# A group-normed, head-wise token-statistics attention block on one core: the first two images get an order of their own, and each image is stored whole

## The chip, the cores and the metric

The kernel runs on one core of one Trainium2 chip. The metric is device microseconds (us) of one execution; the kernel before takes 877.57 us, the median of 3 runs (877.54 to 877.68). The engines are TensorE (PE, with its weight loads PEld), VectorE (DVE), ScalarE (ACT), GpSimd (POOL) and SyncE (SP), which here issues most of the DMA transfers.

## The reference

For each of 32 images x[b] of 384 channels by 1024 pixels (32x32), in float32:

```python
xn   = group_norm(x, 32 groups of 12 channels, eps 1e-5)
w    = Wqkv @ xn                                   # [384, 1024], 12 heads of 32 channels
s    = sum over a head's channels of (w / norm(w over the pixels))**2       # [12, 1024]
Pi   = softmax over the heads of s * temp
dots = sum over the pixels of (Pi / (sum Pi + 1e-8)) * w*w                  # one number a channel
u    = -(w * Pi) / (1 + dots)
y    = x + Wout @ u + b
```

## The kernel before

A tile is 128 partitions (channels) by 1024 pixels, and an image is three tiles. Both products are done in float32 accuracy by splitting each operand into a high part (`XH`, `W1H`, `UH`, `W2H`) and the small remainder (`XL`, `W1L`, `UL`, `W2L`): high by high, low weight by high data, and high weight by low data. So one output tile is nine terms (three kinds by three input tiles k), a term is two matmuls of 512 columns, and a product is 27 terms. Both products write the same three tiles of PSUM, `acc`.

An image goes through these steps.

- SP loads it into one of four slots of `X` (`load`).
- DVE takes its statistics (`group_stats`, L656). They are written to DRAM and read back by group (`write_stats`, `gather_stats`), DVE aggregates them (L683), ACT makes a first value of the inverse root (`group_seeds`, L367 and L369), and DVE refines it into scale and shift (`group_norm`, L690 to L699). Image 0 alone gets its groups' means and variances by two small matmuls (L487, L492) instead of by DRAM.
- ACT writes `XN` (L416) and `XH` (L427), the normed image in float32 and rounded. POOL subtracts them into `XL` (L349). For image 0 DVE makes `XN` and `XL` (L706, L714).
- PE does the first product (L498 from `first_product`). ACT squares the result into `WS` and keeps a copy in `WV` (`square_w` L399, `keep_w` L408).
- DVE turns the sums of squares into weights (`head_sum_weights`, L723 to L729), and PE sums the squares over each head (`head_sums`, L579). DVE does the softmax, with the exponentials on ACT (L738 to L758, L433). `PIT`, the result, goes to DRAM and comes back spread over the channels as `PIB` (`spread_pi` on SP).
- DVE takes the dots (L769), four small steps, and scales the kept tiles (`weigh`, L795). ACT rounds them into `UH` (L389) and DVE subtracts the rest into `UL` (L841).
- PE does the second product, DVE adds bias and x (`finish`, L849), and SP stores each of the three tiles by itself (`store`, L293).

The engines run in software pipeline, each with a hand-written `step(i)`: PE does the first product of image i and then the second product of image i - 1, with the head sums of image i after that product's first six terms. Images 0 and 1 run through the same `step` as all others (`pipeline(..., 0, B)`), images 2 to 29 in a loop of four, and the end is written out. The last image has its own order: `last_product` takes the input tiles k in the outer loop, so that PE can begin with `UH` of tile 0, and `attend_last` does one tile's dots, small steps and weighing before the next tile's. SP takes its issues in the written order, so a load of image i + 2 stands behind the stores of image i - 2 and waits for their landing.

Some idle matmuls on a tile of ones (`idle_turns`, L481) stand where PE would otherwise stand still.

## Time and profile before

| what | value |
|---|---|
| median of 3 runs | 877.57 us (877.54 to 877.68) |
| the profiled execution | 877.32 us |
| its span, first to last instruction | 875.4 us |
| PE busy | 855.1 us (98%) |
| DVE busy | 746.8 us (85%) |
| ACT busy | 528.0 us (60%) |
| POOL busy | 225.5 us (26%) |
| DMA | 158.47 MB, mean 181 GB/s |
| chain that ended last | PE 93%, DVE 3%, DMA 2% |

Time lies almost everywhere on PE. The slices of PE's busy share read 9 tenths from the third to the last but one, so what PE does not fill is in the first two slices (some 44 us) and in the last. The granted clock of TensorE falls below full speed in the first two slices only.

### The profile page before, as it was taken

The page shows a single profiled execution, that of the slowest core. Times are in us where ns is not written, and L with a number is a line of the kernel's source. Part 1 is how long each engine was busy: PE and PEld are TensorE (multiplying, and loading weights), DVE is VectorE, ACT ScalarE, POOL GpSimd, SP SyncE. Part 2 cuts the span into 40 slices and gives each one's busy share as a digit, 9 for nine tenths or more (in the row PEclk, how much of TensorE's full clock was granted, in tenths as well). Part 3 has the DMA queues.
Part 4 walks back from the last instruction along what each step waited for, and adds up shares of the span by engine and source line. Part 5 has one row for each costly group of instructions (what it writes and reads, how often), then busy time and mean ns, then how long its engine had stood idle before and what let it go on. Part 6 is the DMA issues. An engine that isn't in the chain of part 4 may idle for free.

```text
span 875.4 us, 14196 instructions
## 1 busy us (share of the span) xinstructions
PE 855.1 (98%) x4298; PEld 682.2 (78%) x4298; DVE 746.8 (85%) x1377; ACT 528.0 (60%) x676; POOL 225.5 (26%) x101
## 2 busy tenths in 40 slices
PE   6799999999999999999999999999999999999996
PEld 6577787777787777787777787777787777787785
DVE  7598888898888898888889888898888889888767
ACT  3575556676555676555676555677555677555631
POOL 1321233321233331233331133331133331133300
PEclk9899999999999999999999999999999999999999
DMA  7316655446655445665445665545664545664424
GB/s 279 113 42 220 225 167 192 149 178 215 224 185 192 144 176 201 224 198 179 155 170 196 224 204 173 164 171 187 224 218 159 176 160 187 222 224 153 132 74 165
DMA packets 54996, 158.47 MB, mean 181 GB/s; under 512 B 21442, under 2 KB 25794, under 8 KB 51010
## 3 DMA queue, kind: packets, MB, share of 16 engines
q1 hardware_dynamic: 46192, 155.48, 51.9%
q10 hardware_dynamic: 8786, 2.77, 1.3%
q8 instruction: 9, 0.15, 0.1%
q14 instruction: 9, 0.07, 0.0%
HBM read 105.70 MB, written 52.53 MB: 181 GB/s over the span
## 4 chain that ended last, share of the span: by engine, by line
PE 93%; DVE 3%; DMA 2%; issue 1%; ACT 1%; SPq 0%; DVEq 0%; ACTq 0%
PE acc L498 87%; PE scores L579 5%; DMA PIB<-pi 1%; DMA bias<-in_L_conv_out_b 1%; DVE WS L769 1%; DVE stats L656 0%; PE acc L481 0%; DVE XL L714 0%; DVE UL L841 0%; DMA pi<-PIT 0%; DVE WV L812 0%; DVE W2L L630 0%; DVE W1L L630 0%; ACT WV L408 0%; DVE XN L706 0%
## 5 line engine op out<-in xcount | busy, mean ns | idle before, releaser
L349 POOL TENSOR_TENSOR XL<-XN,XH 128x1024 fp32r<-128x1024 f32 x93 | 222.5, 2409 | 589.8 <-ACT XH L427 589.8
L399 ACT ACTIVATE WS<-acc 128x1024 f32<-128x1024 f32 x96 | 97.9, 1020 | 227.4 <-PE acc L498 213.2
L498 PE MATMUL acc<-XH,W1H 128*128 128x512 f32 x576 | 179.1, 392 | 3.9 <-ACT XH L427 3.7
L498 PE MATMUL acc<-UH,W2H 128*128 128x512 f32 x576 | 178.1, 390 | 2.6 <-ACT UH L389 2.5
L498 PE MATMUL acc<-XH,W1L 128*128 128x512 f32 x576 | 178.4, 391 | 0.0
L498 PE MATMUL acc<-UH,W2L 128*128 128x512 f32 x576 | 177.8, 390 | 0.0
L849 DVE SCALAR_TENSOR_TENSOR X<-acc,bias,X 128x1024 f32<-128x1024 f32 x95 | 118.8, 1276 | 38.0 <-PE acc L498 38.0
L498 PE MATMUL acc<-UL,W2H 128*128 128x512 f32 x576 | 149.9, 396 | 0.0
L769 DVE CUSTOM_DVE_ANT_0 WS<-PIB,WS 128x1024 f32<-128x1024 f32 x96 | 117.3, 1223 | 36.5 <-DMA PIB<-pi 35.8
L498 PE MATMUL acc<-XL,W1H 128*128 128x512 f32 x576 | 147.2, 391 | 0.2 <-DVE XL L714 0.2
L389 ACT ACTIVATE UH<-WV 128x1024 fp32r<-128x1024 f32 x96 | 98.1, 1054 | 78.3 <-DVE WV L795 61.2
L498 PEld LDWEIGHTS acc<-UL,W2H 128*128 128x128 f32 x576 | 105.7, 188 | 33.4 <-issue 12.8
L498 PEld LDWEIGHTS acc<-XH,W1H 128*128 128x128 f32 x576 | 108.3, 189 | 28.0 <-issue 2.8
L498 PEld LDWEIGHTS acc<-UH,W2H 128*128 128x128 f32 x576 | 107.9, 188 | 26.3 <-ACT UH L389 3.6
L498 PEld LDWEIGHTS acc<-XL,W1H 128*128 128x128 f32 x576 | 108.8, 189 | 23.2 <-DVE XL L714 0.6
L498 PEld LDWEIGHTS acc<-XH,W1L 128*128 128x128 f32 x576 | 108.7, 189 | 22.8
L498 PEld LDWEIGHTS acc<-UH,W2L 128*128 128x128 f32 x576 | 108.2, 188 | 22.8
L656 DVE BATCH_NORM_STATS2 stats<-X 128x6 f32<-128x512 f32 x192 | 119.7, 679 | 2.5 <-DMA X<-in_x 2.5
L427 ACT ACTIVATE XH<-X,norm 128x1024 fp32r<-128x1024 f32 x96 | 118.1, 1232 | 0.0
L795 DVE SCALAR_TENSOR_TENSOR WV<-WV,dots,PIB 128x1024 f32<-128x1024 f32 x93 | 114.0, 1281 | 1.1
L416 ACT ACTIVATE XN<-X,norm 128x1024 f32<-128x1024 f32 x93 | 114.8, 1235 | 0.0
L841 DVE TENSOR_TENSOR UL<-WV,UH 128x1024 fp32r<-128x1024 f32 x96 | 114.4, 1220 | 0.0
(84 smaller groups left out, 439.9 us busy)
## 6 DMA issues: line engine op xcount, KB each, us to landing
PIB<-pi SPq DMA_DIRECT2D x96, 528.0 KB, 6.1
out_y<-X SPq DMA_DIRECT2D x95, 512.0 KB, 7.4
X<-in_x SPq DMA_DIRECT2D x31, 1536.0 KB, 6.3
gathered<-stats_rows ACTq DMA_DIRECT2D x30, 72.0 KB, 6.7
pi<-PIT SPq DMA_DIRECT2D x96, 16.5 KB
X<-in_x SPq DMA_DIRECT2D x3, 512.0 KB, 4.6
WV<-in_L_conv_qkv_w SPq DMA_DIRECT2D x1, 576.0 KB, 6.7
WS<-in_L_conv_out_w SPq DMA_DIRECT2D x1, 576.0 KB, 7.6
```

The source lines that it names most:

```text
L349: pool.tensor_tensor(XL[:, t, :], XN[:, t, :], XH[:, t, :].bitcast(F32), ALU.subtract).then_inc(xl_done, 1)
L389: act.activation(UH[:, t, :], w_tile(j, t), ACT.Copy).then_inc(uh_done, 1)
L399: act.activation(square_tile(i, t), acc[:, t, :], ACT.Square, accum_out=sumsq[:, t:t + 1]).then_inc(squared, 1)
L416: act.activation(XN[:, t, :], x_tile(j, t), ACT.Identity, bias=shift_j, scale=rstd_j).then_inc(xn_done, 1)
L427: act.activation(XH[:, t, :], x_tile(j, t), ACT.Identity, bias=shift_j, scale=rstd_j).then_inc(xh_done, 1)
L498: last = pe.matmul(out[:, h * BANK:(h + 1) * BANK], w[:, k, m * P:(m + 1) * P], r[:, k, h * BANK:(h + 1) * BANK], start=(n == 0 and k == 0 ...
L579: last = pe.matmul(scores[q * QUAD:(q + 1) * QUAD, 0:N // QUADS], headsum[:, t, :], block_q, start=(t == 0), stop=(t == T - 1))
L656: last = dve.bn_stats(stats[:, t * HALVES + h, :], x_tile(j, t)[:, h * BANK:(h + 1) * BANK])
L769: dve.tensor_tensor_reduce(in_blocks(square_tile(j, t)), PIB[:, t, :, 0:QUAD], in_blocks(square_tile(j, t)), 1.0, 0.0, ALU.mult, ALU.add, ...
L795: dve.scalar_tensor_tensor(in_blocks(w_tile(j, t)), in_blocks(w_tile(j, t)), dots[:, 3, t:t + 1], PIB[:, t, :, 0:QUAD], ALU.mult, ALU.mult ...
L841: dve.tensor_tensor(UL[:, t, :], w_tile(j, t), UH[:, t, :].bitcast(F32), ALU.subtract).then_inc(ul_done[t], 1)
L849: dve.scalar_tensor_tensor(x_tile(j, t), acc[:, t, :], bias[:, t:t + 1], x_tile(j, t), ALU.add, ALU.add).then_inc(y_done, 1)
```

## The change

The first two images no longer run through `step`. Each engine has a written order for them, and `pipeline` starts at image 2.

- PE: the transposes of the second weight stand inside the first product of image 0, behind that product's first six terms, instead of ahead of it. The terms of `XL` of the first two images are put behind the terms of other output tiles (`opening_product`). Between terms stand the small matmuls for the norms of images 1 and 2, which now get group means by matmul as image 0 does (`group_means`, `group_variances`); image 3 is the first by DRAM. The head sums of image 0 stand inside the first product of image 1, those of image 1 ahead of the second product of image 0, and that product runs by input tile k (`product_by_k`, the old `last_product`).
- DVE: `XH` of image 1 is made by DVE (`x_hi`, a one-source instruction as `normalise`), `XN` of it by ACT. `XL` of the third tile of image 0 and all of `W2L` go to POOL. Image 0 is attended tile by tile (`attend_tile`), and the weights for the head sums of image 1 stand after its first tile. The softmax of image 1 stands ahead of the three `UL` of image 0. The statistics of image 3 are spread over the gaps.
- ACT: an order of its own for the first two images, and three more copies of the negated second weight (`minus_w2`, for POOL, which reads no PSUM).
- POOL: `XL` of image 2 waits for DVE's weighing (first tile) and for DVE's last `UL` (the other two).
- SP: for every image but the last there is one store of 1.5 MB behind the third `finish`, in place of three of 512 KB. The last image is still stored in parts.

The diff, cut to what the text speaks of:

```diff
-IDLE_TURNS = (6, 3, 1, 15)
+IDLE_TURNS = (6, 4, 8, 15)
...
-            def store(j, t):
-                if has(j):
-                    sp.wait_ge(y_done, j.counts(T, t + 1))
-                    sp.dma_start(j.of(y_img)[:, t * N:(t + 1) * N], x_tile(j, t)).then_inc(y_stored, 16)
...
+            def store(j):
+                if has(j):
+                    sp.wait_ge(y_done, j.counts(T, T))
+                    sp.dma_start(j.of(y_img), X[:, j.slot, :]).then_inc(y_stored, 16)
...
+            step(FIRST)
+            step(FIRST + 1)
+            write_stats(sp, FIRST + BY_MATMUL)
+            gather_stats(sp, FIRST + BY_MATMUL)
+            pipeline(sp, step, 2, B)
...
+            pool.tensor_tensor(XL[:, T - 1, :], XN[:, T - 1, :], XH[:, T - 1, :].bitcast(F32),
+                               ALU.subtract).then_inc(xl_done, 1)
+            for k in range(T):
+                pool.wait_ge(w2_copied, k + 1)
+                pool.tensor_tensor(W2L[:, k, :], minus_w2[:, k, :], W2H[:, k, :].bitcast(F32),
+                                   ALU.subtract).then_inc(w2_lo, 1)
+            step(FIRST)
+            pool.wait_ge(tile_step, tile_steps(FIRST, T - 1, TILE_STEPS))
+            x_lo(FIRST + 2, 0)
+            pool.wait_ge(ul_done[T - 1], 1)
+            x_lo(FIRST + 2, 1)
+            x_lo(FIRST + 2, 2)
+            pipeline(pool, step, 2, B)
...
+            def first_steps():
+
+                zero, one, two = FIRST, FIRST + 1, FIRST + 2
+                square_w(zero, 0)
+                keep_w(zero, 0)
+                group_seeds(one)
+                square_w(zero, 1)
+                square_w(zero, 2)
+                keep_w(zero, 1)
+                normalise(one, 0)
+                keep_w(zero, 2)
+                exponentials(zero)
+                normalise(one, 1)
+                normalise(one, 2)
+                square_w(one, 0)
+                group_seeds(two)
...
+            opening_product(FIRST, [(0, hi), (1, hi), (0, lo), (2, hi), (1, lo), (2, lo)],
+                            {(0, hi, 2): [turn_w2],
+                             (0, lo, 2): [lambda: pe.wait_ge(w2_copied, T)],
+                             (2, hi, 0): [lambda: group_means(FIRST + 1)],
+                             (2, hi, 2): [lambda: group_variances(FIRST + 1)]})
+            opening_product(FIRST + 1, [(0, hi), (1, hi), (2, hi), (0, lo), (1, lo), (2, lo)],
+                            {(0, hi, 1): [lambda: head_sums(FIRST)],
+                             (0, lo, 1): [lambda: group_means(FIRST + 2)],
+                             (1, lo, 0): [lambda: group_variances(FIRST + 2)]})
+            pe.wait_ge(gn_step, (FIRST + 2).counts(GN_STEPS, GN_AGGREGATED))
+            idle_turns(small[:, P:2 * P], IDLE_TURNS[2])
+            head_sums(FIRST + 1)
+            pe.wait_ge(w2_lo, T)
+            product_by_k(FIRST)
+            pipeline(pe, step, 2, B)
...
+            one, two, three = FIRST + 1, FIRST + 2, FIRST + BY_MATMUL
...
+            for t in range(T):
+                x_hi(one, t)
+            head_sum_weights(FIRST)
+            softmax_shift(FIRST)
+            softmax_divide(FIRST)
+            group_stats(two, range(T))
+            part_moments(two)
+            dve.wait_ge(mm_gn, two.counts(MM_VARIANCES, MM_AGGREGATED))
+            group_stats(three, [0])
+            part_spreads(two)
+            moments_kept(two)
+            group_stats(three, [1])
+            group_norm(two)
+            attend_tile(FIRST, 0)
+            head_sum_weights(one)
+            attend_tile(FIRST, 1)
+            attend_tile(FIRST, 2)
+            dve.memset(wait_cell[:], 0.0).then_inc(u_step, U_STEPS - T)
+            softmax_shift(one)
+            softmax_divide(one)
+            for t in range(T):
+                u_lo(FIRST, t)
+            finish(FIRST, 0)
+            finish(FIRST, 1)
+            group_stats(three, [2])
+            pipeline(dve, step, 2, B)
```

On PE, where the first product of image 0 begins, this stood in a row before (`WS` is the second weight to be turned, `ones` the idle matmuls):

```order
L475 MATMUL scores<-identity,WS 128x128 x3
L475 MATMUL small<-identity,WS 128x128 x3
L475 MATMUL acc<-identity,WS 128x128 x3
L481 MATMUL acc<-ones 128x128
L498 MATMUL acc<-XH,W1H 128x512 x2
L498 MATMUL acc<-XH,W1L 128x512 x2
```

and this stands there now:

```order
L580 MATMUL acc<-XH,W1H 128x512 x2
L580 MATMUL acc<-XH,W1L 128x512 x2
L557 MATMUL scores<-identity,WS 128x128 x3
L557 MATMUL small<-identity,WS 128x128 x3
L557 MATMUL acc<-identity,WS 128x128 x3
L580 MATMUL acc<-XH,W1H 128x512 x2
```

The nine transposes moved from ahead of the product to behind the terms of its first output tile (of the six terms in front of them the last two are shown).

On DVE, from the last `XL` of image 0 on, this stood in a row before (`gathered` is the statistics of image 1 back from DRAM):

```order
L714 TENSOR_TENSOR XL<-XN,XH 128x1024 x3
L656 BN_STATS stats<-X 128x6 x6
L630 SCALAR_TENSOR_TENSOR W2L<-scores,W2H 128x384
L630 SCALAR_TENSOR_TENSOR W2L<-small,W2H 128x384
L630 SCALAR_TENSOR_TENSOR W2L<-acc,W2H 128x384
L909 TENSOR_TENSOR head_temp<-head_mask,temp_o 128x96
L682 MEMSET wait_cell 128x1
L683 BN_AGGR group_mv<-gathered 128x2
L723 TENSOR_SCALAR inv<-sumsq 128x3
L724 RECIPROCAL inv<-inv 128x3
L729 TENSOR_TENSOR headsum<-head_temp,inv 128x96
L690 TENSOR_SCALAR scaled<-group_mv,seed 128x1
```

and this stands there now (`part_mv`, `offset` and `spread` are the norm of image 1 by matmul; the weights of the head sums, `inv` and `headsum`, follow behind the last row):

```order
L832 TENSOR_TENSOR XL<-XN,XH 128x1024 x2
L767 BN_STATS stats<-X 128x6 x6
L774 BN_AGGR part_mv<-stats 128x2
L1028 TENSOR_TENSOR head_temp<-head_mask,temp_o 128x96
L779 TENSOR_SCALAR offset<-small,part_mv 128x1
L781 TENSOR_SCALAR spread<-offset,part_mv 128x1
L787 COPY group_mv<-small 128x2
L801 TENSOR_SCALAR scaled<-group_mv,seed 128x1
L803 TENSOR_SCALAR residue<-scaled,seed 128x1
L808 TENSOR_SCALAR norm<-residue,seed 128x1
L810 TENSOR_SCALAR norm<-group_mv,norm 128x1
L826 TENSOR_SCALAR XH<-X,norm 128x1024 x3
```

The three `W2L` left DVE, the norm of image 1 stands ahead of the head sums' weights of image 0 instead of behind them, and three `XH` came in between.

On DVE, where image 0 is attended, this stands now (before, the three dots, one set of small steps and the three weighings stood behind one another, and the softmax of image 1 behind the `UL`):

```order
L925 SCALAR_TENSOR_TENSOR dots<-pi_tot,dots 128x1
L928 SCALAR_TENSOR_TENSOR WV<-WV,dots,PIB 128x1024
L1050 MEMSET wait_cell 128x1
L856 STREAM_TRANSPOSE scores<-scores 128x256
L857 TENSOR_REDUCE smax<-scores 128x8
L858 TENSOR_TENSOR SE<-scores,smax 128x96
L868 TENSOR_REDUCE ssum<-scores 128x8
L869 RECIPROCAL srec<-ssum 128x8
L870 TENSOR_TENSOR scores<-scores,srec 128x8x12
L875 STREAM_TRANSPOSE PIT<-scores 128x3x32
L876 TENSOR_REDUCE PIT<-PIT 128x3
L957 TENSOR_TENSOR UL<-WV,UH 128x1024 x3
```

The softmax of image 1 moved ahead of the three `UL` of image 0 on which the end of image 0's second product waits.

## Rows read from the trace of the kernel before

**Rows 1.** Busy time by stretch: us, busy (instructions) by engine, granted clock, DMA.

```profile
25.00:45.00 20.00, 14.22 (x66) 9.81 (x66) 9.41 (x27) 12.18 (x16) 7.08 (x3) 0.83 0.25 83
```

**Rows 2.** Timeline (start, us, engine, line), PE: first terms of images 2 and 15, then UH.

```profile
66.89 0.62 PE L498 MATMUL acc<-XH,W1H 128*128 128x512 f32 x2
...
407.10 0.62 PE L498 MATMUL acc<-XH,W1H 128*128 128x512 f32 x2
...
419.34 0.62 PE L498 MATMUL acc<-UH,W2H 128*128 128x512 f32 x2
```

**Rows 3.** Timeline, the opening around image 0's first product, PE, DVE and ACT.

```profile
13.13 1.48 DVE L630 SCALAR_TENSOR_TENSOR W1L<-acc,W1H 128x384 fp32r<-128x384 f32 x3
...
13.25 3.51 ACT L427 ACTIVATE XH<-X,norm 128x1024 fp32r<-128x1024 f32 x3
...
13.86 0.85 PE L475 MATMUL scores<-identity,WS 128*128 128x128 f32 x3
...
14.53 2.25 DVE L706 TENSOR_SCALAR XN<-X,norm 128x1024 f32<-128x1024 f32 x3
...
15.78 0.61 PE L481 MATMUL acc<-ones 128*128 128x128 f32 x2
...
16.69 3.49 DVE L714 TENSOR_TENSOR XL<-XN,XH 128x1024 fp32r<-128x1024 f32 x3
...
20.10 3.65 DVE L656 BATCH_NORM_STATS2 stats<-X 128x6 f32<-128x512 f32 x6
```

**Rows 4.** Timeline, image 0's norm by matmul: mean, offset, copy of the moments, shift.

```profile
9.77 0.42 PE L487 MATMUL small<-part_mv,group_mean 128*128 128x1 f32 x2
...
10.23 0.22 DVE L668 TENSOR_SCALAR offset<-small,part_mv 128x1 f32<-128x1 f32 x1 [1.08 <-PE small L487]
...
11.44 0.16 DVE L676 COPY group_mv<-small 128x2 f32<-128x2 f32 x1
...
13.00 0.21 DVE L699 TENSOR_SCALAR norm<-group_mv,norm 128x1 f32<-128x1 f32 x1
```

**Rows 5.** Timeline, the last image's head sums and softmax, and DVE's next instruction.

```profile
840.61 1.50 PE L579 MATMUL scores<-WS,headsum 128*32 128x256 f32 x24
...
842.17 0.47 DVE L738 STREAM_TRANSPOSE scores<-scores 128x256 f32<-128x256 f32 x1 [1.23 <-PE scores L579]
...
844.86 1.27 DVE L849 SCALAR_TENSOR_TENSOR X<-acc,bias,X 128x1024 f32<-128x1024 f32 x1
```

**Rows 6.** Timeline, image 0: head sums' weights and head sums, end of softmax, first dots.

```profile
30.79 0.17 DVE L723 TENSOR_SCALAR inv<-sumsq 128x3 f32<-128x3 f32 x1 [1.20 <-ACT WS L399]
...
31.51 1.50 PE L579 MATMUL scores<-WS,headsum 128*32 128x256 f32 x24 [1.91 <-DVE headsum L729]
...
36.57 0.25 DVE L758 TENSOR_REDUCE PIT<-PIT 128x3 f32<-128x96 f32 x1
...
43.34 1.23 DVE L769 CUSTOM_DVE_ANT_0 WS<-PIB,WS 128x1024 f32<-128x1024 f32 x1 [4.14 <-DMA PIB<-pi]
```

**Rows 7.** Timeline, DVE: dots of two tiles of the last image, attended by tile.

```profile
853.11 1.22 DVE L769 CUSTOM_DVE_ANT_0 WS<-PIB,WS 128x1024 f32<-128x1024 f32 x1
...
856.28 1.22 DVE L769 CUSTOM_DVE_ANT_0 WS<-PIB,WS 128x1024 f32<-128x1024 f32 x1
```

**Rows 8.** Page, costliest groups: out<-in, count, busy, mean ns, idle before.

```profile
L349 POOL TENSOR_TENSOR XL<-XN,XH 128x1024 fp32r<-128x1024 f32 x93 | 222.5, 2409 | 589.8 <-ACT XH L427 589.8
...
L769 DVE CUSTOM_DVE_ANT_0 WS<-PIB,WS 128x1024 f32<-128x1024 f32 x96 | 117.3, 1223 | 36.5 <-DMA PIB<-pi 35.8
```

**Rows 9.** Page, DMA issues: count, KB each, median us from issue to landing.

```profile
X<-in_x SPq DMA_DIRECT2D x31, 1536.0 KB, 6.3
...
stats_rows<-stats SPq DMA_DIRECT2D x1, 18.0 KB, 2.7
```

**Rows 10.** Timeline, a steady step: load issue of image i + 2, first statistics of it.

```profile
416.22 0.35 SPq L280 DMA_DIRECT2D X<-in_x  x1
...
423.65 1.28 DVE L656 BATCH_NORM_STATS2 stats<-X 128x6 f32<-128x512 f32 x2
```

408 lines of the change are left out of this document (231 added, 177 removed).

## The prediction, made before the changed kernel ran

> **What bounds the kernel now.** I read the slices of the page first: PE is full but for the first two slices and the last. Then the timeline of a steady step. PE's step begins at 66.89 for image 2 and at 407.10 for image 15 [rows 2], 340.21 us for 13 images, 26.17 each. A first product of 27 terms takes 419.34 - 407.10 = 12.24, so a term takes 0.453. Two products and the 1.50 of head sums [rows 5] make 25.98 of the 26.17: a steady step is PE alone, and what frees another engine there is worth nothing. The time to be had lies ahead of image 2. Of the 20 us from 25 to 45, PE worked 14.22, at a mean granted clock of 0.83 [rows 1]. The figure to forecast is therefore when image 2's first term starts: 66.89 before.
>
> The changed opening is worked out below as a chain in the clock of the trace of before; until 14.6 nothing differs on PE's way.
>
> **The change part by part.**
>
> *W2's transposes behind six terms.* The product needs W1L, ready at 13.13 + 1.48 = 14.61, and the XH of ACT, one each 3.51 / 3 = 1.17: ready at 14.4, 15.6 and 16.76 [rows 3]. So its first six terms start at 14.66 and end, the last two behind the third XH, at 17.72. The nine transposes and waits took 15.78 - 13.86 = 1.92: 19.64. Six terms (2.72) 22.36, three terms of XL (1.36) 23.72, two more 24.63. Hidden below: two XL on DVE by 19.0, the third on POOL (2.41 each [rows 8]) by 21.5; image 1's statistics, 3.65, by 22.7. ACT's three extra copies lie in its wait for the product.
>
> *Norm of image 1 by matmul.* Image 0's mean matmul to DVE's next step is 10.23 - 9.77 = 0.46 [rows 4]. The mean costs PE some 0.3, four terms 1.81, then the variances: DVE copies them 0.46 later, at 27.2. From copy to shift took 13.21 - 11.44 = 1.77: 29.0. PE fills this with the two last XL groups, 2.72, to 29.8.
>
> *XH of image 1 on DVE.* No row shows this instruction with a rounded (fp32r) output. Nearest are XN, the same instruction with a float32 output, 2.25 for three, and XL, fp32r with two inputs, 3.49 for three [rows 3]. It reads one tensor and two scalars as XN does, so I take 2.25: first tile 29.75, last 31.2. The upper end puts 1.24 more on the chain; a gain below XN has no reason.
>
> The trace shows one-source float32 at 0.75 a tile and two-source at 1.16 [rows 3]. The Trainium skill, "VectorE: DVE Perf Modes", section on mode 2×_2P, has fp32 one-source operations from SBUF to SBUF at two results a clock, two-source ones at one. Read as a rule of width, it gives 2.25 for fp32r too; read for float32 alone, 3.49, and the time would be that of rival 1.
>
> *Head sums and softmax of image 0.* From the weights' first instruction to the head sums it was 31.51 - 30.79 = 0.72 [rows 6]: 31.92. PE, with four terms of image 1 done by 31.6, waits 0.3, where before it stood for 1.91. From head sums to DVE's next instruction it was 844.86 - 840.61 = 4.25 [rows 5]: 36.2.
>
> *Image 2's norm on DVE.* Ten statistics at 3.65 / 6 = 0.61 are 6.1. The small steps took 13.21 - 9.77 = 3.44 in image 0 [rows 4]; ACT's and part of PE's lie beneath statistics here, so I take 2.4 (between 1.4 and 3.4): 44.7. Two covers are thin. PE reaches image 2's variances at 31.95 + 1.5 + 18 terms (8.16) + 0.3 = 41.9, DVE's spread is ready about 42.0. The third XL of image 1, on POOL behind ACT's XN (one before the exponentials, two after), is ready near 40.8 and wanted at 41.0. Each microsecond that either is late goes into the chain. PIB is no cover to fear: 6.8 after PIT [rows 6], 42.8.
>
> *Attention by tile, softmax of image 1 ahead of UL.* A tile takes 856.28 - 853.11 = 3.17 [rows 7]: 47.9. Image 1's head-sum weights, 0.7: 48.6. Two more tiles: 54.9. DVE's softmax is 844.86 - 842.17 = 2.69 [rows 5], with the exponentials some 0.1 late behind the last UH: 57.7. Three UL as three XL, 3.49 [rows 3]: 61.2. PE has the head sums and the 18 UH terms behind it by then, and has seven UL terms left, 3.17 and 0.05: 64.4. So image 2 starts at 64.4 instead of 66.89, 2.5 sooner. What is late next is DVE, busy without a gap from 36 to 61; PE stands still some 2 us ahead of image 1's head sums and about 2 more waiting for UL.
>
> *POOL's new work* is off the chain: three W2L of 384 columns, even at 2.41 each [rows 8], end at 28.7 and XL of image 1 can't begin before 33.
>
> *Whole stores.* In a steady step they change neither PE nor, by the bytes, DMA. DVE waited 35.8 in all for PIB [rows 8], behind which two stores were queued; now PIB has the queue to itself. Once it costs: the first store stands behind SP's write and gather of image 3's statistics, written when DVE has made them (65.7). With 2.7 for the write [rows 9] and 0.6 of issue the store goes out at 69 or later, lands as a load of its size does, 6.3 later, and load 4, again 6.3, lands near 81.7 (83 with the write queued behind others). DVE asks 423.65 - 407.10 = 16.55 into the step [rows 10], at 81.0. So DVE stands 0.7 to 2.0 once, and image 2's softmax, its PIB and image 3's head sums come that much later. The cost to PE is between 0 and 2.0; I take 0.3, as the earlier PIB takes up most of it.
>
> The sum: 2.5 - 0.3 = 2.2. The profiled execution took 877.32, of that the span is 875.4 and 1.9 lies around it. It would take 875.1, its median 877.57 - 2.2 = 875.4. The tail keeps its own order; its one change, store 30 as a whole, is issued some 20 us ahead of the end.
>
> **The rivals.**
>
> 1. *XH on DVE runs at the two-source rate.* For: no row has fp32r with one source. Against: rows 3 as read above. The chain has 1.24 more: gain 1.0, 876.6.
> 2. *The clock falls.* Before, the mean granted clock was 0.83 in a stretch in which PE was idle for 5.8 of 20 us [rows 1]; now PE stands still before image 1's head sums. The clock lost there is 20 x 0.17 = 3.4, that is 6.8 at half speed (1.2 instead of 2.4 GHz). From 48.6 that reaches 55.4: six terms instead of twelve are done then, the other twelve end at 61.0, and nine UL terms follow: 65.1. That is 0.7 off the gain: 876.1. Against: eight idle turns stand ahead of the gap.
> 3. *Slower: the whole store lands late in every step.* The store is issued at about the same place as the third store before; a load asked for more than 16.55 - 6.3 = 10.25 into the step makes DVE wait in every step. Before, it went out 416.22 - 407.10 = 9.12 into it [rows 10]. So from 1.1 more than before each further half microsecond costs up to 28 steps x 0.5 = 14: 889.5. For: 1.5 MB instead of 512 KB behind the third finish. Against: a load of the same bytes takes 6.3 [rows 9], and no other store is in flight with it.
> 4. *The order gives nothing*: one of the thin covers (XL of image 1, the variances, the gather of image 3) is 2 us or more late, and image 2 starts where it did: 877.5.
>
> **How the numbers follow.** The forecast 0.60, rival 1 0.15, rival 2 0.12, rival 3 0.06, rival 4 0.07. About 0.2%, 1.75 us, is what a measurement of this kernel can tell from no change: faster is below 875.8. The forecast case spreads by the bound of the small steps (1.0) and of load 4 (-0.3 to 1.7), from 874.3 to 876.4, some four fifths of it below 875.8; rival 2 gives a third of its chance to faster. Faster 0.53, same 0.40, slower 0.07. The range of 8 in 10 takes in the forecast's low end and rivals 1 and 2 with small additions: 874.2 to 877.2.
>
> **What would show it.** In the trace after: image 0's first terms at 14.7; XH of image 1 on DVE in 2.2 to 2.3 for three; head sums of image 0 near 31.9 and PIT near 36; DVE without a gap to the third UL near 61.2; image 2's first term near 64.4; DVE's wait for X of image 4 of 0.7 to 2.0; steps of 26.17 after it. Wrong are: three XH in 3.5; half clock after 48; any steady step longer than 26.17; or a first term of image 2 later than 66.

## The result and the profile after

The changed kernel takes 873.76 us (median, 873.38 to 873.94) against 877.57 (877.41 to 878.12 in the same comparison); the ratio is 0.9957, with a 95% interval of 0.9945 to 0.9968. That is 3.8 us faster; 2.2 had been forecast, and 873.76 lies 0.4 below the lower end of the range. The profiled execution took 873.38 us, with a span of 871.5.

Stretches of the timeline of the changed kernel, in the columns of [rows 1] (stretch, its length, busy time of PE, PEld, DVE, ACT and POOL, granted clock, DMA share, GB/s):

```profile
25.00:45.00 20.00, 20.00 (x113) 15.61 (x112) 15.09 (x40) 12.66 (x22) 7.18 (x3) 1.00 0.29 94
45.00:65.00 20.00, 17.14 (x92) 12.41 (x91) 18.07 (x39) 12.08 (x14) 7.16 (x3) 1.00 0.26 83
```

PE is full from 25 to 45, where it worked 14.22 of 20 before at a granted clock of 0.83. What it still misses lies between 45 and 65, and the granted clock is full there too.

Timeline of PE in the changed kernel (start, us, engine, line): image 0's first six terms, W2's transposes, the next term; then the head sums of image 1, and the first terms of image 2 and of the last image, which answer to [rows 2, 3]:

```profile
14.24 1.22 PE L580 MATMUL acc<-XH,W1H 128*128 128x512 f32 x2 [0.18 <-DVE W1L L741]
15.26 0.91 PE L580 MATMUL acc<-XH,W1L 128*128 128x512 f32 x2
16.01 0.63 PE L580 MATMUL acc<-XH,W1H 128*128 128x512 f32 x2
16.48 0.62 PE L580 MATMUL acc<-XH,W1L 128*128 128x512 f32 x2
...
17.86 0.49 PE L557 MATMUL scores<-identity,WS 128*128 128x128 f32 x3
18.19 0.49 PE L557 MATMUL small<-identity,WS 128*128 128x128 f32 x3
...
18.77 0.71 PE L580 MATMUL acc<-XH,W1H 128*128 128x512 f32 x2
...
47.55 1.50 PE L672 MATMUL scores<-WS,headsum 128*32 128x256 f32 x24 [1.92 <-DVE headsum L847]
...
63.30 0.62 PE L580 MATMUL acc<-XH,W1H 128*128 128x512 f32 x2
...
821.72 0.62 PE L580 MATMUL acc<-XH,W1H 128*128 128x512 f32 x2
```

Image 2 starts at 63.30 instead of 66.89, 3.59 sooner (2.5 forecast). From there to the last image are 29 steps, 821.72 - 63.30 = 758.42, 26.15 each; before it was 758.66, because one step (images 4 to 5) took 26.37. The tail is as it was. So nearly the whole gain is made before image 2, and the last 0.2 is one long step less. These are single executions: in the three other profiled runs with the old opening image 2 starts at 66.28 to 66.50, in four others with the new one at 62.75 to 63.32, so a difference of half a microsecond there can be scatter.

In the opening two things moved against each other. The nine transposes, which took 1.92 in the old place, take 18.77 - 17.86 = 0.91 in the new one. The first terms became slower in exchange: they follow each other at 1.02 and 0.75 and only then at 0.47.

Timeline of DVE in the changed kernel: XH of image 1, softmax of image 0, first dots, the three UL:

```profile
28.02 2.26 DVE L826 TENSOR_SCALAR XH<-X,norm 128x1024 fp32r<-128x1024 f32 x3
...
32.58 0.47 DVE L856 STREAM_TRANSPOSE scores<-scores 128x256 f32<-128x256 f32 x1 [1.62 <-PE scores L672]
...
43.65 1.23 DVE L884 CUSTOM_DVE_ANT_0 WS<-PIB,WS 128x1024 f32<-128x1024 f32 x1
...
56.45 3.49 DVE L957 TENSOR_TENSOR UL<-WV,UH 128x1024 fp32r<-128x1024 f32 x3
```

XH as fp32r took 2.26 for three, as taken. Each later place is 1.1 to 1.3 ahead of the forecast clock, by what the opening gained: first dots 43.65 for 44.7, end of UL 59.94 for 61.2.

The page of the changed kernel, its rows for the dots and for the transfers, which answer to [rows 8, 9]:

```profile
L884 DVE CUSTOM_DVE_ANT_0 WS<-PIB,WS 128x1024 f32<-128x1024 f32 x96 | 115.3, 1222 | 9.1 <-DMA PIB<-pi 7.8
...
q14 instruction: 40, 0.33, 0.1%
...
PIB<-pi SPq DMA_DIRECT2D x96, 528.0 KB, 5.2
...
out_y<-X SPq DMA_DIRECT2D x31, 1536.0 KB, 6.3
```

VectorE's waits for PIB fell from 35.8 to 7.8 us, PIB's landing from 6.1 to 5.2. The line of queue 14 (packets, MB) looks harmless; before, it had 9 packets. The experiments below turn on it.

Timeline of SP and then of DVE in the changed kernel: statistics of image 3, store 0, load 4, first statistics of image 4:

```profile
64.65 0.33 SPq L272 DMA_DIRECT2D stats_rows<-stats  x1
66.18 0.52 SPq L280 DMA_DIRECT2D gathered<-stats_rows  x1
67.07 0.37 SPq L316 DMA_DIRECT2D out_y<-X  x1
72.40 0.37 SPq L303 DMA_DIRECT2D X<-in_x  x1
```

```profile
80.15 1.28 DVE L767 BATCH_NORM_STATS2 stats<-X 128x6 f32<-128x512 f32 x2
```

The store landed within 5.3, the load left at 72.40, and the first statistics of image 4 have no wait in front of them. Load 4 cost nothing.

### The profile page after: what moved, and what is told of

It is laid out like the page before. It is cut to its first block, busy times and chain, and to the rows that moved or that the text cites. A ratio compares the mean times of both kernels' runs of the same rounds, so it can differ in the third digit from the quotient of the medians.

```text
span 871.5 us, 14048 instructions
## 1 busy us (share of the span) xinstructions
PE 855.4 (98%) x4322; PEld 682.3 (78%) x4322; DVE 748.8 (86%) x1389; ACT 526.5 (60%) x676; POOL 230.9 (26%) x105
## 4 chain that ended last, share of the span: by engine, by line
PE 95%; DVE 3%; issue 1%; DMA 1%; ACT 0%; DVEq 0%; ACTq 0%
PE acc L580 89%; PE scores L672 5%; DVE WS L884 1%; DMA bias<-in_L_conv_out_b 1%; DVE WV L928 0%; PE acc L563 0%; DVE UL L957 0%; ACT UH L438 0%; DVE W1L L741 0%; DVE stats L767 0%; PE acc L557 0%; DVE dots L923 0%; DVE dots L925 0%; DVE dots L921 0%; PE small L574 0%
## 5 line engine op out<-in xcount | busy, mean ns | idle before, releaser
L884 DVE CUSTOM_DVE_ANT_0 WS<-PIB,WS 128x1024 f32<-128x1024 f32 x96 | 115.3, 1222 | 9.1 <-DMA PIB<-pi 7.8
L476 ACT ACTIVATE XH<-X,norm 128x1024 fp32r<-128x1024 f32 x93 | 114.5, 1233 | 0.0
L910 DVE SCALAR_TENSOR_TENSOR WV<-WV,dots,PIB 128x1024 f32<-128x1024 f32 x90 | 110.3, 1281 | 1.1
```

The source lines that it names most:

```text
L476: act.activation(XH[:, t, :], x_tile(j, t), ACT.Identity, bias=shift_j, scale=rstd_j).then_inc(xh_done, 1)
L884: dve.tensor_tensor_reduce(in_blocks(square_tile(j, t)), PIB[:, t, :, 0:QUAD], in_blocks(square_tile(j, t)), 1.0, 0.0, ALU.mult, ALU.add, ...
L910: dve.scalar_tensor_tensor(in_blocks(w_tile(j, t)), in_blocks(w_tile(j, t)), dots[:, 3, t:t + 1], PIB[:, t, :, 0:QUAD], ALU.mult, ALU.mult ...
```

## The experiments

All on the chip. Times are medians; "in the loop" is the time from image 2's first term to the last image's, 29 steps, 758.4 at 26.15 each; "packets" are the instruction packets of queue 14 in the page. The kernel before was measured again beside each group of runs, with medians of 876.86 to 877.57, so medians of different groups can differ by 0.7 for that alone. The ratios take this out, and 0.001 in a ratio is 0.9 us.

| run | time (range) | ratio to before (95%) | image 2's first term | in the loop | packets |
|---|---|---|---|---|---|
| before | 877.57 | 1 | 66.89 | 758.66 | 9 |
| after | 873.76 (873.38 to 873.94) | 0.9957 (0.9945 to 0.9968) | 63.30 | 758.42 | 40 |
| a_three_stores | 875.94 (875.16 to 878.77) | 0.9993 (0.9984 to 1.0002) | 62.83 | 761.37 | 40 |
| b_whole_stores | 877.20 (876.69 to 877.83) | 0.9999 (0.9990 to 1.0009) | 66.28 | 758.44 | 9 |
| a_w2_first | 872.88 (872.66 to 873.13) | 0.9952 (0.9939 to 0.9966) | 62.56 | 758.44 | 40 |
| a_warm | 872.27 (872.26 to 872.76) | 0.9946 (0.9933 to 0.9960) | 62.18 | 758.44 | 40 |
| a_three_short | 879.69 (878.46 to 882.69) | 1.0036 (1.0024 to 1.0049) | 63.32 | 764.34 | 40 |
| b_long | 877.72 (877.09 to 878.22) | 1.0009 (1.0001 to 1.0018) | 66.29 | 758.44 | 10 |
| a_idle0 | 873.87 (873.48 to 874.44) | 0.9965 (0.9952 to 0.9977) | 63.66 | 758.44 | 40 |
| a_all_three | 871.49 (870.39 to 873.29) | 0.9943 (0.9930 to 0.9956) | 59.78 | 759.00 | 40 |
| a_three_pad_act | 875.63 (874.66 to 877.57) | 0.9987 (0.9978 to 0.9996) | 62.75 | 760.32 | 40 |
| a_three_pad_dve | 876.14 (875.38 to 876.64) | 0.9989 (0.9980 to 0.9998) | 65.55 | 758.69 | 10 |
| a_pool_free | 882.32 (881.64 to 882.90) | 1.0059 (1.0045 to 1.0072) | 71.36 | 758.45 | 40 |
| a_weights_behind | 881.81 (880.41 to 882.46) | 1.0048 (1.0034 to 1.0061) | 71.52 | 758.45 | 40 |
| b_moved | 879.71 (878.09 to 880.57) | 1.0025 (1.0016 to 1.0034) | 66.50 | 762.43 | 40 |
| a_three_moved | 874.18 (872.91 to 876.46) | 0.9968 (0.9955 to 0.9980) | 63.05 | 758.90 | 10 |
| a_warm_w2 | 871.72 (871.47 to 873.00) | 0.9938 (0.9926 to 0.9951) | 61.62 | 758.45 | 40 |
| a_xh_act | 878.16 (876.50 to 880.38) | 1.0008 (0.9999 to 1.0017) | 66.67 | 759.93 | 40 |

**The stores: a_three_stores and b_whole_stores.** The theory at this point was that the gain is the opening's alone; the rival, that the whole stores carry part of it. One run takes them away from the changed kernel, one gives them to the kernel before.

```diff
-                store(i - 2)
+                store(i - 2, 2)
...
                 spread_pi(i)
+                store(i - 1, 0)
+                store(i - 1, 1)
```

> The changed kernel with the three stores of 512 KB per image put back. Theory (all of the gain is made ahead of image 2, the stores are worth nothing): 873.8, within 0.3 of the changed kernel, steps of 26.15, and DVE waits for PIB again as before (some 36 us in all instead of 7.8). Rival (the whole store carries a part of what the forecast lacked, 1.6): slower than the changed kernel by 0.5 to 1.6, and steps longer than 26.15.

> The kernel before with one store per image and nothing else changed. Theory: 877.6, as before within 0.3; DVE's wait for PIB falls from 35.8 to some 10 us and the time does not move, since PE bounds the step. Rival: faster by 0.5 to 1.6.

The two answers don't fit either theory alone. In the old order whole stores are worth nothing (877.20); taken out of the new order they cost 2.2 by the medians and 3.2 by the ratios (0.9993 against 0.9957). The opening is not where they act: image 2 starts at 62.83. The loop is: 761.37 instead of 758.42, in long steps of 26.2 to 26.6.

**W2's transposes and PE's pace at the start: a_w2_first and a_warm.**

```diff
+            turn_w2()
             pe.wait_ge(weights_lo, T)
             opening_product(FIRST, [(0, hi), (1, hi), (0, lo), (2, hi), (1, lo), (2, lo)],
-                            {(0, hi, 2): [turn_w2],
-                             (0, lo, 2): [lambda: pe.wait_ge(w2_copied, T)],
+                            {(0, lo, 2): [lambda: pe.wait_ge(w2_copied, T)],
```

a_w2_first also has three idle turns ahead of the product, as the kernel before, instead of four. And a_warm:

```diff
-            pe.wait_ge(consts_loaded, 32)
             pe.wait_ge(ones_set, 1)
+            idle_turns(acc[:, T - 1, 0:P], 10)
+            pe.wait_ge(consts_loaded, 32)
```

> The changed kernel with the nine transposes of W2 ahead of image 0's first product again. By the prediction's own prices (1.92 for them in either place, terms at 0.453) the product would start at 15.4 instead of 14.2 with all XH but the last there, and everything behind it would come 1.1 sooner: 872.7. By what the trace after shows (PE works at half its later rate until about 16: the transposes cost 1.92 ahead of the product but 0.91 behind it, and the first terms then cost 0.91 and 0.75 instead of 0.47), both ends are nearly equal: six terms end at 18.5 against 18.77 for terms and transposes: 0.2 sooner, 873.6.

> The changed kernel with ten more idle turns on PE, from about 1 us on, ahead of its wait for the bias. Theory (PE reaches its full rate about 9.6 us after its first matmul, 15.7 in the trace after with a first matmul at 6.1): full rate from about 11; image 0's terms take 0.46 each from the first on and are held by the third XH alone, so they end 0.56 sooner, and image 2's first term comes at 62.7 instead of 63.3: 873.2. Rival (the rate rises by the clock time since the launch or by the kind of matmul): first term of 1.02 as before, 873.8.

Timeline of PE in a_w2_first: the transposes, then the first and the seventh term of image 0:

```profile
13.32 0.85 PE L557 MATMUL scores<-identity,WS 128*128 128x128 f32 x3
13.96 0.85 PE L557 MATMUL small<-identity,WS 128*128 128x128 f32 x3
...
15.10 0.85 PE L580 MATMUL acc<-XH,W1H 128*128 128x512 f32 x2
...
18.09 0.61 PE L580 MATMUL acc<-XH,W1H 128*128 128x512 f32 x2
```

Timeline of PE in a_warm: its first work, six transposes of W1, image 0's first terms:

```profile
1.06 4.59 PE L563 MATMUL acc<-ones 128*128 128x128 f32 x20 [1.06 <-DVE gn_eps L736]
...
10.08 0.93 PE L557 MATMUL acc<-identity,WV 128*128 128x128 f32 x6
...
13.51 0.73 PE L580 MATMUL acc<-XH,W1H 128*128 128x512 f32 x2 [1.61 <-DVE W1L L742]
14.08 0.62 PE L580 MATMUL acc<-XH,W1L 128*128 128x512 f32 x2
```

Ahead of the product, three transposes follow the next three after 0.64, behind it after 0.33: the same work at half the pace. In one trace the pace goes with the place in time, not with the transposes. In a_w2_first the transposes use up the slow stretch, half of it in the wait for W1L, and the seventh term starts at 18.09 instead of 18.77. So this step of the change shows no gain over the old place, and probably lost a little: a_w2_first is 0.9 faster by the medians (872.88 for 873.76) and 0.4 by the ratios, whose intervals overlap. By the medians it lies near the 872.7 expected from the prediction's prices, by the ratios at 873.3, between that and the 873.6 expected from the slow stretch. The traces can't settle it, as the seventh term starts anywhere from 18.09 to 18.77 in profiled runs that have the transposes where the change put them.

In a_warm PE works from 1.06 on; six transposes take 0.93 instead of 1.52, the first terms follow each other at 0.57 and 0.46, and image 2 starts 1.12 sooner. The time is 1.5 lower by the medians (872.27) and 1.0 by the ratios, whose intervals overlap. The theory had the full rate from about 11 and 873.2; the twelve idle turns from 6.25 on already take 1.60 instead of 2.93. An early start is not the whole cause of the pace, though. All three kernels with idle turns from 1.06 on were at full pace by about 10 (0.92 or 0.93 for that row). Of the fifteen other traces, all with PE's first work between 5.87 and 6.52, twelve have the six transposes in 1.52, and three have them in 0.91 or 0.92, as this row of PE in a_xh_act (its first work is at 6.02) shows; the other two are b_long and b_moved:

```profile
10.57 0.91 PE L559 MATMUL acc<-identity,WV 128*128 128x128 f32 x6
```

What decides the pace without the early work, no run shows. The granted-clock column reads 1.00 in 6 to 10 and in 12 to 16 of a_w2_first and of a_warm, that is its upper level of 2.4 GHz; here the spacing of the rows shows what the column does not. In the kernel before it is the same: the page's clock row reads 9 in the first slice, where the transposes ran at half pace [rows 3], and 8 in the second alone.

**What lengthens the steps: a_three_short and b_long.** The packets of queue 14 suggested that the changed program's loop is read again in each turn (a turn is four images). The changed loop has four register instructions more on ScalarE and three more on VectorE. a_three_short removes them from a_three_stores, b_long puts them into the kernel before.

```diff
-                    dve.wait_ge(stats_gathered, j.counts(16, 16 - 16 * BY_MATMUL))
+                    dve.wait_ge(stats_gathered, j.counts(16))
...
+            dve.memset(wait_cell[0:P // 2], 0.0).then_inc(stats_written, 16 * (BY_MATMUL - 1))
+            dve.memset(wait_cell[P // 2:P], 0.0).then_inc(stats_gathered, 16 * (BY_MATMUL - 1))
```

> The changed kernel with three stores of 512 KB an image (which ran 875.94), and with its loop as long as the loop before: two semaphores of the statistics are raised once at the start, so that the loop's waits on them need no register instruction of their own (four fewer on ScalarE and three on VectorE in a turn of four images). Theory one: with these seven instructions the loop of the changed program is read from memory again in every turn (40 instruction packets on queue 14, 9 before), and one packet of 8 KB lies between the writes of pi and the reads of PIB in one step of four (at 479.8, where the third PIB is issued 0.6 late); with three stores no step has room for that. Then this kernel shows 9 packets, all steps at 26.15 but one or two, and 873.5 to 874.3. Theory two: the new opening itself leaves the loop at the edge, whatever its instructions: 875.9 again, with steps of up to 26.6.

> The kernel before, with nothing changed but the values of three waits on the statistics (the two semaphores are raised by 64 at the start and the waits by as much), which gives its loop four register instructions more on ScalarE and three on VectorE in a turn, as the changed kernel has. Theory one (instructions read again in every turn, harmless only beside whole stores): about 40 instruction packets on queue 14, steps of 26.3 to 26.6 in one or two of every four, and 879 to 880.5. Theory two (the opening alone makes the difference, or where the loop's code lies): 877.2 to 877.6 as the kernel before.

Both expectations of theory one missed. The shorter loop has 40 packets still and is slower yet, with one step of four at 26.9 to 27.4. The longer loop in the old program has 10 and runs at 26.15. So the length of the loop is not the cause; whether the packets are was still open.

**PE's idle turns: a_idle0.**

```diff
-IDLE_TURNS = (6, 4, 8, 15)
+IDLE_TURNS = (6, 4, 0, 15)
```

> The changed kernel without the eight idle turns of TensorE ahead of image 1's head sums. Rival 2 of the prediction said that TensorE's clock may fall in this stretch. In the changed kernel TensorE stood 1.9 us there and the granted clock stayed 1.00. Without the idle turns it stands about 3.9 us. If such a stop costs nothing: 873.8, the idle turns are no part of the gain. If the pace falls after it (the head sums and image 0's second product at half pace, 1.1 us of work for 0.6): 874.3 to 874.5 at a pace that recovers within a microsecond or two.

Timeline of PE in a_idle0: the head sums of image 1, the first UH terms, the UL terms of image 0 and image 2's first term; and the stretch 48 to 50:

```profile
47.31 2.79 PE L672 MATMUL scores<-WS,headsum 128*32 128x256 f32 x24 [3.70 <-DVE headsum L847]
50.03 1.22 PE L580 MATMUL acc<-UH,W2H 128*128 128x512 f32 x2
...
59.58 4.24 PE L580 MATMUL acc<-UL,W2H 128*128 128x512 f32 x18
63.66 0.62 PE L580 MATMUL acc<-XH,W1H 128*128 128x512 f32 x2
```

```profile
48.00:50.00 2.00, 2.00 (x20) 0.68 (x12) 1.86 (x7) 1.96 (x2) 0.00 (x0) 0.50 0.00 0
```

After a stop of 3.70 the granted clock is 0.50 (1.2 GHz) and the head sums take 2.79 instead of 1.50. In the changed kernel PE stands twice for VectorE's UL, 0.38 and 0.40. Here it reaches the UL terms at 59.58 instead of 57.85 and waits for none of them, so that room takes up a part of the loss and no more. From the head sums' start to image 2's first term it is 63.66 - 47.31 = 16.35 instead of 63.30 - 47.55 = 15.75. The idle turns keep the clock, as they should, and are worth 0.6 in the trace; the ratios say 0.7 (0.9965 against 0.9957) and the medians 0.1, and neither is clear of its interval.

**POOL's waits: a_pool_free.** The change keeps POOL's XL of image 2 back until VectorE has weighed and written UL. The prediction priced that at nothing.

```diff
-            pool.wait_ge(tile_step, tile_steps(FIRST, T - 1, TILE_STEPS))
             x_lo(FIRST + 2, 0)
-            pool.wait_ge(ul_done[T - 1], 1)
```

> The changed kernel without the two waits that hold POOL's three XL tiles of image 2 back until VectorE has weighed image 0's last tile and written its last UL. POOL then makes them from about 48 on, beside VectorE's dots, weighing and UL. If the two engines hinder each other where both read two tensors, the rows of VectorE in 48 to 60 grow: up to 1.5 us later for image 2's first term, 874 to 875.5. If not, 873.8 and the rows keep 1.22, 1.28 and 1.16: that part of the change is worth nothing. The prediction gave it no term of its own. I take 873.8.

Timeline of a_pool_free: third dot and UL on DVE, and XL on POOL:

```profile
50.48 3.43 DVE L882 CUSTOM_DVE_ANT_0 WS<-PIB,WS 128x1024 f32<-128x1024 f32 x1
...
58.56 7.87 DVE L955 TENSOR_TENSOR UL<-WV,UH 128x1024 fp32r<-128x1024 f32 x3
```

```profile
50.26 2.57 POOL L378 TENSOR_TENSOR XL<-XN,XH 128x1024 fp32r<-128x1024 f32 x1 [10.44 <-ACT XH L474]
59.63 5.71 POOL L378 TENSOR_TENSOR XL<-XN,XH 128x1024 fp32r<-128x1024 f32 x2 [6.81 <-ACT XH L474]
```

I had taken 873.8; it was 882.32. A dot of 1.22 that comes 0.22 behind the start of an XL lasts 3.43: it ends one normal duration after the XL has (50.26 + 2.57 = 52.83, and 1.2 more is 54.0). Three UL beside two XL take 7.87 instead of 3.49. POOL's own rows grow too. The Trainium skill, "SBUF — State Buffer", section "SBUF: two separate sides", says that VectorE with two SBUF inputs and GpSimd share a pair of ports that whoever starts first holds for the whole instruction. The trace agrees: the loser waits the whole instruction out, it does not run slower. What follows on PE is worse than the 6.6 that VectorE loses: it stands 2.36 before the third tile's UH terms and runs the first three of them at half pace, and waits 1.19 and 2.56 for UL.

**The place of the head sums' weights: a_weights_behind.**

```diff
             attend_tile(FIRST, 0)
-            head_sum_weights(one)
             attend_tile(FIRST, 1)
             attend_tile(FIRST, 2)
+            head_sum_weights(one)
```

> The changed kernel with the weights of image 1's head sums behind the three tiles of image 0 instead of behind the first. The tiles then end 0.58 sooner, at 53.2, the weights at 53.8, TensorE's head sums 1.6 to 1.8 later at 55.4 to 55.6, and softmax begins there instead of at 53.77: image 2's first term and the end 1.6 to 1.85 later, 875.4 to 875.7. If the weights' place is worth nothing (VectorE or ScalarE late elsewhere): 873.8.

Timeline of a_weights_behind, DVE, POOL and PE:

```profile
53.40 2.21 DVE L847 TENSOR_TENSOR headsum<-head_temp,inv 128x96 f32<-128x96 f32 x1
```

```profile
53.16 2.35 POOL L378 TENSOR_TENSOR XL<-XN,XH 128x1024 fp32r<-128x1024 f32 x1 [13.41 <-DVE WV L928]
```

```profile
55.67 2.79 PE L672 MATMUL scores<-WS,headsum 128*32 128x256 f32 x24 [10.18 <-DVE headsum L847]
58.39 1.22 PE L580 MATMUL acc<-UH,W2H 128*128 128x512 f32 x2
```

1.6 to 1.85 had been expected, 8.2 was measured in the trace. Three things were left out. The weights' last instruction, 0.26 long, has two SBUF inputs and waits 2 us for an XL that starts ahead of it. PE takes its work in order: behind the head sums stand the 18 UH terms of image 0, which it does before 57.85 in the changed kernel and begins at 58.39 here. And after a stop of 10.18 the head sums run at half pace.

**Where the loop lies: a_three_pad_act and a_three_pad_dve.** Empty instructions in the opening move an engine's loop further along in its program.

```diff
             act.wait_ge(ones_set, 2)
+            for _ in range(20):
+                act.wait_ge(ones_set, 1)
```

> The changed kernel with three stores an image (875.94, 40 instruction packets on queue 14 and a long step in every turn of the loop), with ten empty instructions of ScalarE at its start, where it stands until 11.2 anyway. They move ScalarE's loop further along in memory (its first instruction from the 67th to the 77th place of ScalarE's program, 75th in before). Theory one: not the length of the loop but where it lies decides whether it is read again in every turn, and ScalarE's is the one: about 9 packets, steps of 26.15, 873.5 to 874.3. If it is VectorE's: 40 packets again and 875.5 to 876.5. Theory two (the packets are no cause of the long steps): packets gone but the long steps stay, 875.9.

> The same with 58 empty instructions of VectorE at its start instead (its loop from the 146th to the 204th place, 130th in before), where it waits for the first tile of X from 2.2 to 4.55. Theory one with VectorE's loop as the one that is read again: about 9 packets, steps of 26.15, and 873.5 to 874.5 (up to 1 more if the empty instructions last longer than the wait for X). If it is ScalarE's: 40 packets and 875.5 to 877. Theory two: the long steps stay whatever the packets do.

ScalarE's loop moved changes nothing: 40 packets, 760.32 in the loop. VectorE's loop moved from the 146th to the 204th place does: 10 packets, 758.69. But the empty instructions lasted 0.1 us each and put the opening 2.7 back, so the time of 876.14 could not settle it.

**The same without that cost: b_moved and a_three_moved.** b_moved is the kernel before, VectorE's loop moved from the 130th to the 150th place by empty instructions in its first wait for X. a_three_moved is a_three_stores with 68 of them spread over VectorE's waits.

```diff
+            for _ in range(40):
+                dve.wait_ge(ones_set, 1)
             group_stats(FIRST, range(T))
             first_group_moments()
```

> The kernel before, three stores and its own opening, with twenty empty instructions on VectorE while it waits for the first tile of X. They move its loop from the 130th to the 150th place of VectorE's program; the changed kernel's loop, which is read again in every turn, begins at the 146th. Theory one (where VectorE's loop lies decides, and with three stores a step has no room for the packets): about 40 instruction packets on queue 14 instead of 9, long steps of 26.3 to 27 in every turn, and 879 to 880.5. Theory two (the new opening makes the long steps): 9 or 40 packets, but 877.0 to 877.5 as the kernel before.

> The changed kernel with three stores, and 68 empty instructions of VectorE spread over its waits in the opening (20 ahead of the first statistics, the others in waits of 0.6 to 1.6 us), which move its loop from the 146th to the 214th place. Theory one: about 10 packets, steps of 26.15 but for one or two, image 2's first term at 62.8 to 64 (each empty instruction lasted 0.1 us, so up to 1 us may stick out), and 873.5 to 874.8. Theory two: 875.9 or more.

DMA queues of b_moved in one turn of its loop, 470 to 575 (queue: packets, MB, share):

```profile
q1 hardware_dynamic: 5616, 19.28, 53.9%
...
q14 instruction: 5, 0.04, 0.1%
```

The kernel before in the same stretch has no line of queue 14:

```profile
q1 hardware_dynamic: 5615, 19.26, 55.0%
q10 hardware_dynamic: 1152, 0.37, 1.4%
```

One microsecond of b_moved, 483 to 484, in 40 slices of 25 ns, GB/s:

```profile
GB/s 0 0 0 0 0 11 37 48 48 48 53 53 48 53 48 48 53 48 42 32 11 0 0 0 0 0 0 0 328 0 0 0 0 0 0 0 0 0 0 0
...
q14 instruction: 1, 0.01, 3.4%
```

Timeline of b_moved: PIB's issues, and the third dot:

```profile
482.94 1.85 SPq L314 DMA_DIRECT2D PIB<-pi  x3
484.98 3.42 SPq L293 DMA_DIRECT2D out_y<-X  x3
```

```profile
493.09 1.23 DVE L769 CUSTOM_DVE_ANT_0 WS<-PIB,WS 128x1024 f32<-128x1024 f32 x1 [2.08 <-DMA PIB<-pi]
```

This is the long step of that turn. At 483.7 an instruction packet of some 8 KB passes while PIB's transfers are being issued; the third tile of PIB is there at 493.09, 6.69 into the step, where it was 4.85 in the step before. The dots, the weighing, UL and the head sums' weights all follow late, and PE's step takes 27.46. In six turns of b_moved a packet passes beside PIB's issues like this; five of these steps take 26.50 to 27.46, and the sixth, which begins at 592.32 behind a packet at 589.8, takes 26.15. Why one packet of 8 KB puts PIB off by up to 2 us, no run shows. The kernel before, with nothing changed but the place of VectorE's loop, has become 2.2 slower (879.71; 3.8 in the loop of the profiled run). And the changed kernel with three stores, its loop moved out of that place, takes 874.18 instead of 875.94, its loop 758.90, where the excess over even steps is almost all in one step of 26.61, again behind a packet beside PIB's issues (164.9). Theory one holds in this form: where VectorE's loop lies decides whether it is read again in each turn; three stores leave a step no room for that, whole stores mostly do. In the changed kernel the third dot comes about 3.8 into a step, and 5.28 in the one that begins at 272.53, behind a packet at 269.9 beside PIB's issues from 269.06 on; the steps stay at 26.15. The room is thin: a_xh_act below has whole stores too, and two of its steps behind such a packet take 27.37 and 26.43.

The Trainium skill, "Runtime: NRT & Kernel Launch", section "Instruction fetch mechanics", says that an engine holds only a window of its program, and that a taken branch to a place outside it forces a read by DMA. The trace agrees that a loop may be read again in every turn, five packets each; its packets on this queue are 0.33 MB / 40, some 8 KB, where the page gives blocks of 16 KiB.

**Two steps of the opening: a_warm_w2 and a_xh_act.** a_warm_w2 has both edits of a_warm and a_w2_first. a_xh_act gives image 1's XH back to ScalarE:

```diff
                 square_w(zero, 2)
+                for t in range(T):
+                    x_hi(one, t)
...
-            for t in range(T):
-                x_hi(one, t)
             head_sum_weights(FIRST)
```

> The changed kernel with ten idle turns ahead of TensorE's first wait (alone 872.27) and W2's transposes ahead of the product again (alone 872.88). At full pace TensorE waits 1.6 us for W1L from 11.9, the nine transposes need 0.9 there and so are free: image 2's first term at 61.3 instead of 62.18, and 871.3. If W2's weights come too late for that place (POOL copies them until 12.3): 871.6 to 871.9. With the statistics as a third edit it was 871.49, with two long steps behind the opening; without them the steps should be 26.15 throughout.

> The changed kernel with XH of image 1 on ScalarE, as the kernel before has it, instead of VectorE. On VectorE the three took 2.26 in the changed kernel. ScalarE needs 1.13 each and has image 0's last square to do first, which ends at 30.25: the three XH end near 33.6, and the copies and XN behind them come 3.4 later, while VectorE's head-sum weights come 2.3 sooner, at 28.7 or when the last square is there, 30.3. TensorE has the head sums at 30.9 in both cases; image 1's terms start at 31.4 to 33.6, the first late by 0 and the last by 2. I take image 2's first term 0.5 to 2.6 later and 874.3 to 876.4, most likely 875.5. If VectorE's XH is worth nothing: 873.8.

a_warm_w2 came out as in its second case: W2's weights are there at 12.6, the product starts at 13.70 instead of 13.51, and image 2's first term comes 0.56 sooner than in a_warm. The medians say as much, 871.72 for 872.27, but the ranges of the two overlap.

Timeline of a_xh_act, ACT and PE, and its stretch 31 to 34:

```profile
29.49 3.49 ACT L476 ACTIVATE XH<-X,norm 128x1024 fp32r<-128x1024 f32 x3
```

```profile
30.86 1.19 PE L582 MATMUL acc<-XH,W1H 128*128 128x512 f32 x2 [2.42 <-ACT XH L476]
...
34.38 1.50 PE L674 MATMUL scores<-WS,headsum 128*32 128x256 f32 x24
```

```profile
31.00:34.00 3.00, 3.00 (x8) 2.31 (x8) 0.00 (x0) 3.00 (x4) 0.00 (x0) 0.50 0.01 3
```

VectorE's XH is worth 3.4 at image 2's first term, and with a loop 1.5 longer 4.4 in all; 0.5 to 2.6 had been expected. At the term itself it is rather 4: this run had its full pace early, and its seventh term at 18.09 instead of 18.77. The 1.5 in the loop are the two long steps named above. The head sums stand behind image 1's first four terms on PE, so they wait for XH as well, and after a stop of 2.42 PE runs these terms at a granted clock of 0.50.

**Together: a_all_three.** It adds to a_warm_w2 the statistics of image 2 in VectorE's waits.

```diff
+            group_stats(two, [0])
             moments_kept(one)
...
             head_sum_weights(FIRST)
+            group_stats(two, [1])
             softmax_shift(FIRST)
...
-            group_stats(two, range(T))
+            group_stats(two, [2])
```

> The changed kernel with three edits of the opening together: ten idle turns of TensorE ahead of its first wait (alone 872.27), W2's transposes ahead of the product again (alone 872.88; with TensorE at full pace their 0.9 us now fit into the 1.6 us in which it waits for W1L), and the statistics of image 2's first two tiles in VectorE's waits of 1.5 us at 24.7 and 1.6 us at 31 instead of behind softmax (with the two matmuls for its mean and variance and ScalarE's seeds earlier). From 872.27: 0.9 less for the transposes, and between 0 and 1.4 less for the statistics, since the first PIB tile of image 0, issued at 37.6, lands some 5 to 6 us later and the first dot, now at 43.65, can't begin before. 870.4, range 869.9 to 871.4. If the three don't add up (the first dot waits for PIB, the product for W2's weights): 871.4 or more.

Image 2 starts at 59.78, 7.1 sooner than before and earlier than any other, but the time of 871.49 is not measurably below a_warm_w2's 871.72, and its runs scatter over 2.9 us. Its profiled run has steps of 26.56 and 26.30 behind the opening. In the first of them the earlier opening meets its own load: VectorE waits 0.98 for X of image 4 (first statistics at 77.70), PIB of image 3 is issued at 84.04, 1.89 ahead of the step instead of 2.97, and the third dot starts 5.96 into it instead of 4.01. The other stands behind a packet beside PIB's issues (162.5). Both versions are below the changed kernel, by 2.0 to 2.3 by the medians and 1.2 to 1.7 by the ratios, whose intervals still overlap, and 5 to 6 below the one before.

## Why the prediction missed

In the opening the mechanism was right and the size was off, by several terms that point the same way. The step that failed by most is the chain's first, W2's transposes behind six terms: put at 1.92 from a row at half pace, they took 0.91 in the new place. With the slower first terms and an earlier W1L the step ended at 18.77 where 19.64 was forecast, and from there image 2 came 1.1 sooner than the forecast 64.4.

**What held.** The time is made ahead of image 2, and each later step is PE alone. XH on VectorE goes at the one-source rate (2.26 for three, 2.25 taken), so rival 1 falls; the rule of the Trainium skill, "VectorE: DVE Perf Modes", section on mode 2×_2P, that a one-source operation on fp32 gives two results a clock, holds here for fp32r too, read as a rule of width. From copy to XH 1.77, softmax 4.25 (31.01 to 35.26), the tiles 3.18 and the UL 3.49 are as they were worked out. Image 2's norm took 8.39 for 8.5. Rival 2 falls: the clock stayed full behind a stop of 1.92, with the idle turns ahead of it. Its price of 0.7 was about right, as a_idle0 has 0.6, but the working was not: it left out that the head sums, too, run at half pace (2.79 instead of 1.50), and it had that pace for 6.8 us where a_idle0 shows some 5.4, from 47.31 to 52.76. Rival 3 falls with the steps of 26.15, rival 4 with 63.30.

**What missed, with its size.** The gain of the profiled execution is 877.32 - 873.38 = 3.9, and 2.2 was the sum. The gap of 1.7 comes from these terms:

- *W2's transposes, 1.92, were mis-sized: 0.91.* The term was taken from a row at half pace and moved to a place where PE runs at full pace: 1.0 too much.
- *The first six terms, 3.06, took 3.62* (14.24 to 17.86). They inherited the slow stretch: 0.56 too little. Together the two make 0.45 of the gap. That is a saving against my sum, not against the old place: a_w2_first, with the transposes there again, is not slower than the changed kernel but 0.4 to 0.9 faster.
- *"Until 14.6 nothing differs"*: W1L was ready at 14.19, 0.42 sooner, since PE's first wait, for the bias, ended at 6.09 and not at 6.52. It ended between 5.87 and 6.26 in the other profiled runs that keep that wait, so this most likely belongs to the profiled run of before and not to the change.
- *Load 4, 0.3: it cost nothing.* The gather followed the write of the statistics after 1.5, not 2.7, and the store landed in 5.3.
- *The steps of before were taken as even.* One of them was 0.2 long.
- Small terms of the chain (the mean's matmul, the weights, the norm) make the rest, 0.2 to 0.3.

**The range.** Its low end came from the small steps and load 4 alone. It had no term for PE's pace at the start: the durations of [rows 3] were carried over as if they belonged to the instructions, and a bound for the transposes from a faster row would have put the low end 1 us lower. Its own two lows, 1.0 for the small steps and 0.3 for load 4, put together give 874.1 and not the 874.3 that stands there.

**What was priced at nothing and is not nothing.** POOL's waits (8.6 when taken out, by the medians) and the weights' place (8) are in the changed kernel, so their missing price did not move the sum, but the prediction named neither as a cover. That whole stores change neither PE nor DMA in a steady step is borne out for PE in the old program only (877.20 against 877.18 beside it). In the new one VectorE's loop is read again in every turn, and without whole stores 2 to 3 of the gain would have gone. So that the steps came out even, as forecast, is in part luck: the prediction had neither the packets nor the room that whole stores make for them, and the two cancel. The prediction could not have read this from the trace of before, which has 9 packets in all; it shows in the page of after.

## What to carry to other kernels

A duration read at the start of a kernel holds for that place; before moving work away from there, compare its row with the same form later on, and try giving TensorE idle work from its first microsecond. When a change adds or removes instructions ahead of a loop, look at the instruction packets in the page: a loop that is read again needs room in its tightest wait, and a few empty instructions in an idle wait may move it out of that place (875.94 became 874.18 here). A GpSimd instruction that reads two tensors is priced by the VectorE rows with two SBUF inputs that start during it, and a stop on PE by all that stands behind it in PE's order.

## What the runs showed of the hardware

- A VectorE instruction with two SBUF inputs waits for the end of a running GpSimd tensor_tensor: 0.26 became 2.21, 1.22 became 3.43. One-source statistics and the softmax rows beside an XL kept their times.
- With its first work at about 6 us, PE was still at half pace at 12 in twelve of fifteen traces (in the changed kernel until about 16) and at full pace by 11 in three; with its first work at 1 it was at full pace by about 10 in all three. The granted-clock column reads 1.00 in 6 to 10 and 12 to 16 of a_w2_first and a_warm alike. Later stops show in the column: 1.00 after 1.92, 0.50 after 2.42, 3.70 and 10.18.
- The kernel before became 2.2 us slower when only VectorE's loop was moved by 20 places; with that came five instruction packets of 8 KB in a turn of 105 us, 0.1% of the DMA engines' time, and long steps where one of them passed beside PIB's issues. VectorE's loop at the 146th, 148th and 150th place of its program was read again, at the 130th, 132nd, 204th and 214th not. Where exactly the border lies, and why a_three_short lost 3.8 more than a_three_stores with as many packets, stays open.
- An empty instruction on VectorE, that is two waits for a semaphore that has long been raised, lasted 0.1 us (in a_three_pad_dve 50 of them stand in the 5.11 ahead of the first statistics).
